# Attention scores from three 16-bit parts of queries and keys, with key tiles filled from scratch memory

### What is the reference?

```
h = _layernorm(x) * (1 + ca) + sa
qkv = h @ W_qkv + b_qkv
q, k, v = jnp.split(qkv, 3, axis=-1)          # each to (8, 16 heads, 512, 8)
scores = jnp.einsum('bhqd,bhkd->bhqk', q, k) / np.sqrt(DK)
scores = jnp.where(causal, scores, -jnp.inf)
attn = softmax(scores, axis=-1)
out = jnp.einsum('bhqk,bhkd->bhqd', attn, v)
x = x + ga * (out @ W_out + b_out)
```

### What does the change do?

Queries and keys are split into three bf16 parts (high, middle, low) in place of two 32-bit ones. The parts are laid out as six products of 8 rows, 48 rows for a head, and stored to scratch memory in that layout by six transfers for each batch, each of which writes every part twice. From there four transfers for each slot fill tiles of their own for every group: two heads share a query tile (rows 0 to 48 and 49 to 97), and the key tile of one head has its 48 rows and a row of ones, with zeros in the other rows, which are set once. The same tiles serve the pass for the maxima and the exact scores, so the masked copies of the keys go, and so do the separate bf16 copies. The maxima are transposed at once in place of four times. In the projection stage the low part moves to GpSimd and the middle part is a new ScalarE operation.

```diff
@@ -31,6 +31,9 @@
...
 S_ROW = HG * DK
+PIECES = 6
+KROWS = PIECES * DK
+QROWS = KROWS + 1
...
@@ -57,21 +60,24 @@
     step(nc.vector.tensor_tensor(root, root, half, ALU.mult))
-def load_own_queries(sp, keep, b, g):
-    for j in range(HG):
-        rows = slice(S_ROW * g + DK * j, S_ROW * g + DK * (j + 1))
-        sp.dma_start(keep["q_own"][rows, g, j, :], keep["q_bf"][rows, bass.ds(b * L, L)]).then_inc(keep["q_own_in"][g], 16)
-def load_pack(sp, keep, b, g):
-    par, src, cols = g % 2, slice(S_ROW * g, S_ROW * (g + 1)), bass.ds(b * L, L)
-    for slot, piece in ((1, "k_hi"), (2, "k_lo"), (3, "k_hi")):
-        sp.dma_start(keep["k_pack"][S_ROW * slot:S_ROW * (slot + 1), par, :], keep[piece][src, cols]).then_inc(keep["k_in"][par], 16)
-    for slot, piece in ((1, "q_hi"), (2, "q_hi"), (3, "q_lo")):
-        sp.dma_start(keep["q_pack"][S_ROW * slot:S_ROW * (slot + 1), par, :].bitcast(F32), keep[piece][src, cols])\
-            .then_inc(keep["q_in"][par], 16)
+def load_packs(sp, keep, b, g):
+    cols, landed = bass.ds(b * L, L), keep["packs_in"][g]
+    for odd in range(2):
+        start, heads = QROWS * odd, slice(HG * g + odd, HG * (g + 1), 2)
+        sp.dma_start(keep["k_own"][start:start + KROWS, g, odd:HG:2, :], keep["k_rows"][:, heads, cols]).then_inc(landed, 16)
+        sp.dma_start(keep["q_pack"][start:start + QROWS, g, :, :], keep["q_rows"][:, heads, cols]).then_inc(landed, 16)
+def store_pieces(sp, keep, b):
+    cols, done = slice(b * L, (b + 1) * L), keep["stored"][min(b, 1)]
+    pairs = ((slice(0, 1), slice(1, 3)), (slice(1, 2), slice(1, 3)), (slice(0, 3, 2), slice(0, 2)))
+    for n, both in enumerate(pairs):
+        for which, rows in enumerate((keep["k_rows"], keep["q_rows"][0:KROWS])):
+            slots = rows.rearrange("(s r) h t -> (r h) s t", r=DK)
+            sp.dma_start(slots[:, 2 * n:2 * n + 2, cols],
+                         keep["pieces"][:, which, both[which], cols].broadcast_to([128, 2, L])).then_inc(done, 16)
 def qkv_phase(nc, io, keep):
@@ -85 @@
-        q_hi, q_lo, k_hi, k_lo = (keep[n] for n in ("q_hi", "q_lo", "k_hi", "k_lo"))
-        q_bf, k_bf, v_all = keep["q_bf"], keep["k_bf"], keep["v_all"]
+        v_all = keep["v_all"]
+        hi, mid, lo = ([keep["pieces"][:, which, at, :] for which, at in places]
+                       for places in (((0, 0), (1, 1)), ((0, 1), (1, 2)), ((0, 2), (1, 0))))
+        rest, wqk, wqk_done = sb("rest", [128, 2, 2, L]), sb("wqk", [128, 2, D]), sem("wqk_done")
...
             v_aug = keep["v_aug"]
-            pool.dma_start(keep["head_mask"][:], io["head_mask"]).then_inc(set_in, 16)
-            pool.dma_start(one_rows[:], io["one_rows"]).then_inc(set_in, 16)
             pool.dma_start(keep["above"][:, L - 128:L], io["above"]).then_inc(set_in, 16)
-            nc.gpsimd.memset(keep["q_own"][:].bitcast(F32), 0.0)
-            nc.gpsimd.memset(keep["q_pack"][:].bitcast(F32), 0.0)
+            nc.gpsimd.memset(keep["q_pack"][:], 0.0).then_inc(packs_set, 1)
...
                 nc.gpsimd.memset(v_aug[:, :, :, :, part].rearrange("p a t j d -> p (a t j) d"), value)
-            nc.gpsimd.memset(keep["k_pack"][:], 0.0).then_inc(zeroed, 1)
-            pool.wait_ge(set_in, 48)
-            pool.wait_ge(zeroed, 1)
-            nc.gpsimd.tensor_scalar(keep["k_pack"][:].rearrange("p a n -> p (a n)"),
-                                    keep["k_pack"][:].rearrange("p a n -> p (a n)"), one_rows[:], None, ALU.add)\
-                .then_inc(packs_set, 1)
             nc.gpsimd.memset(keep["above"][:, 0:L - 128], 0.0)
+            pool.wait_ge(w_in, 48)
+            nc.gpsimd.tensor_copy(wqk[:].rearrange("c w (r h) -> c w r h", r=DK),
+                                  wqkv[:, 0:2 * D].rearrange("c (w h r) -> c w r h", w=2, r=DK)).then_inc(wqk_done, 1)
+            for odd in range(2):
+                nc.gpsimd.tensor_copy(keep["k_own"][:, :, odd:HG:2, :],
+                                      ident[:, None, None, QROWS * odd + KROWS:QROWS * (odd + 1)].broadcast_to([128, G, 2, L]))\
+                    .then_inc(packs_set, 1)
+            pool.wait_ge(set_in, 16)
             nc.gpsimd.tensor_copy(keep["above_bf"][:], keep["above"][:, L - 128:L])
-            pool.wait_ge(w_in, 48)
             nc.gpsimd.tensor_copy(keep["ident_bf"][:], ident[:])
-            with pool.Fori(0, NB) as b:
-                pool.wait_ge(hi_done, b * 2 + 1)
-                nc.gpsimd.tensor_copy(q_bf[:, bass.ds(b * L, L)], q_hi[:, bass.ds(b * L, L)]).then_inc(q_bf_done, 1)
+            for b in range(NB):
+                cols = slice(b * L, (b + 1) * L)
+                for which in range(2):
+                    pool.wait_ge(mid_done, 2 * b + which + 1)
+                    nc.gpsimd.tensor_tensor(lo[which][:, cols], rest[:, b % 2, which, :], mid[which][:, cols], ALU.subtract)\
+                        .then_inc(lo_done, 1)
...
@@ -142,19 +151,23 @@
...
             sp.wait_ge(packs_set, 1)
-            sp.wait_ge(q_bf_done, 1)
-            load_own_queries(sp, keep, 0, 0)
-            sp.wait_ge(lo_done, 1)
-            load_pack(sp, keep, 0, 0)
-            for g in range(1, G):
-                load_own_queries(sp, keep, 0, g)
+            sp.dma_start(keep["q_rows"][KROWS, :, :], keep["q_pack"][0:H, :, :, :]).then_inc(zero_rows_in, 16)
+            for b in range(NB):
+                sp.wait_ge(lo_done, 2 * b + 2)
+                store_pieces(sp, keep, b)
+                if b == 1:
+                    sp.wait_ge(packs_set, 3)
+                    sp.wait_ge(zero_rows_in, 16)
+                    sp.wait_ge(keep["stored"][0], 96)
+                    for g in range(G):
+                        load_packs(sp, keep, 0, g)
...
             act.dma_start(wqkv[:], io["wqkv"]).then_inc(w_in, 16)
-            act.dma_start(bias_qk[:], io["bias_qk"]).then_inc(w_in, 16)
+            act.dma_start(bias_qk[:], io["bias_qk"].rearrange("(h r) w -> r h w", r=DK)).then_inc(w_in, 16)
...
@@ -180,21 +193,20 @@
...
                 par, cols = b % 2, slice(b * L, (b + 1) * L)
-                act.wait_ge(q_done, b + 1)
-                nc.scalar.activation(q_hi[:, cols].bitcast(F32R), q_ps[par][:], ACT.Identity,
-                                     bias=bias_qk[:, 0:1]).then_inc(hi_done, 1)
-                act.wait_ge(k_done, b + 1)
-                nc.scalar.activation(k_hi[:, cols].bitcast(F32R), k_ps[par][:], ACT.Identity,
-                                     bias=bias_qk[:, 1:2]).then_inc(hi_done, 1)
+                for which, (done, acc) in enumerate(((k_done, k_ps), (q_done, q_ps))):
+                    act.wait_ge(done, b + 1)
+                    nc.scalar.activation(hi[which][:, cols], acc[par][:], ACT.Identity,
+                                         bias=bias_qk[:, 1 - which:2 - which]).then_inc(hi_done, 1)
...
                     modulate(b + 2)
-                act.wait_ge(hi_done, 2 * b + 2)
-                nc.scalar.activation(k_bf[:, cols], k_hi[:, cols], ACT.Copy)
...
                                      ACT.Copy).then_inc(v_copied, 1)
+                for which in range(2):
+                    act.wait_ge(rest_done, 2 * b + which + 1)
+                    nc.scalar.activation(mid[which][:, cols], rest[:, par, which, :], ACT.Copy).then_inc(mid_done, 1)
...
@@ -237,12 +249,12 @@
...
                 par, cols = b % 2, slice(b * L, (b + 1) * L)
-                dve.wait_ge(hi_done, 2 * b + 1)
-                nc.vector.scalar_tensor_tensor(q_lo[:, cols].bitcast(F32R), q_ps[par][:], bias_qk[:, 0:1],
-                                               q_hi[:, cols], ALU.add, ALU.subtract)
-                dve.wait_ge(hi_done, 2 * b + 2)
-                nc.vector.scalar_tensor_tensor(k_lo[:, cols].bitcast(F32R), k_ps[par][:], bias_qk[:, 1:2],
-                                               k_hi[:, cols], ALU.add, ALU.subtract).then_inc(lo_done, 1)
+                if b >= 2:
+                    dve.wait_ge(lo_done, 2 * b - 2)
+                for which, acc in enumerate((k_ps, q_ps)):
+                    dve.wait_ge(hi_done, 2 * b + which + 1)
+                    nc.vector.scalar_tensor_tensor(rest[:, par, which, :], acc[par][:], bias_qk[:, 1 - which:2 - which],
+                                                   hi[which][:, cols], ALU.add, ALU.subtract).then_inc(rest_done, 1)
...
@@ -289,10 +301,10 @@
...
                 if not first:
-                    pe.wait_ge(lo_done, b - 1)
+                    pe.wait_ge(rest_done, b * 2 - 2)
                     pe.wait_ge(v_copied, b - 1)
-                nc.tensor.matmul(q_ps[par][:], wqkv[:, 0:D], hT[:, par, :], start=True, stop=True).then_inc(q_done, 1)
-                nc.tensor.matmul(k_ps[par][:], wqkv[:, D:2 * D], hT[:, par, :], start=True, stop=True).then_inc(k_done, 1)
+                nc.tensor.matmul(k_ps[par][:], wqk[:, 1, :], hT[:, par, :], start=True, stop=True).then_inc(k_done, 1)
+                nc.tensor.matmul(q_ps[par][:], wqk[:, 0, :], hT[:, par, :], start=True, stop=True).then_inc(q_done, 1)
```

(94 more changed lines are left out.)

### What does the profiler show before the change?

How to read it: one execution, slowest core, us unless ns; L and a number is a source line. 1 busy time by engine, 2 the same in 40 slices (tenths; PEclk the granted TensorE clock), 3 DMA queues, 4 the chain that set the end, 5 groups by cost and what they waited for, 6 DMA issues and landing times. The chain is left out here.

```text
span 700.9 us, 15658 instructions
## 1 busy us (share of the span) xinstructions
PE 581.3 (83%) x4054; PEld 409.7 (58%) x4086; DVE 502.8 (72%) x1499; ACT 449.2 (64%) x818; POOL 362.0 (52%) x580
## 2 busy tenths in 40 slices
PE   3778999999999999999865580489999999999910
PEld 2443555555555555554465470468888888888810
DVE  6977888788888888888028898768766666666537
ACT  2662888888888888887720776545555555555543
POOL 6120666666666666665527100056666666666435
PEclk9995999999999999999995555589999999999965
DMA  5100222222222222222298920011111111111166
GB/s 161 29 3 23 55 78 77 79 80 81 82 76 82 76 82 77 81 79 73 80 248 224 336 82 0 0 43 46 47 47 45 45 45 45 45 45 47 31 184 187
DMA packets 52886, 56.84 MB, mean 81 GB/s; under 512 B 8576, under 2 KB 34560, under 8 KB 52848
## 3 DMA queue, kind: packets, MB, share of 16 engines
q1 hardware_dynamic: 46144, 43.80, 22.0%
q0 software_dynamic: 4640, 9.38, 4.9%
q10 hardware_dynamic: 2064, 3.21, 1.8%
HBM read 24.97 MB, written 17.50 MB: 61 GB/s over the span
## 5 line engine op out<-in xcount | busy, mean ns | idle before, releaser
L451 DVE CUSTOM_DVE_ANT_0 b_unused<-b_max_ps,above 128x512 f32<-128x512 f32 (+2 forms) x384 | 186.0, 512 | 55.6 <-PE b_max_ps L478 38.7
L642 POOL TENSOR_SCALAR_AFFINE_SELECT b_probs<-b_probs 128x256 f32<-128x256 f32 (+1 forms) x320 | 109.6, 362 | 122.3 <-ACT b_probs L592 89.6
L592 ACT ACTIVATE b_probs<-b_ab_ps 128x1024 f32<-128x1024 f32 x128 | 131.0, 1027 | 23.2 <-PE b_ab_ps L506 21.2
L478 PE MATMUL b_max_ps<-k_bf,q_own 128*128 (+4 forms) x481 | 120.3, 309 | 6.4 <-DVE b_row_max L451 3.8
L1252 POOL DMA_INDIRECT d_h<-h_rows,src x71 | 68.8, 969 | 89.0 <-POOLq L675 66.4
L1258 POOL DMA_INDIRECT y_rows<-d_y,dst x71 | 70.0, 985 | 54.5 <-DVE d_y L1425 54.5
L506 PE MATMUL b_ab_ps<-q_pack,b_k_own 128*128 128x512 f32 (+2 forms) x384 | 96.3, 359 | 0.7 <-ACT b_probs L592 0.7
L536 PE MATMUL b_o_ps<-b_probs,v_aug 128*32 128x512 f32 (+3 forms) x1024 | 94.8, 444 | 1.2 <-POOL b_probs L642 1.1
L478 PEld LDWEIGHTS b_max_ps<-k_bf,q_own 128*128 128x128 bf16 x512 | 42.5, 98 | 83.7 <-DVE b_row_max L451 71.3
L1411 DVE TENSOR_TENSOR d_g<-d_silu,d_ps 128x512 f32<-128x512 f32 x71 | 48.8, 688 | 44.7 <-PE d_ps L1294 23.0
L506 PEld LDWEIGHTS b_ab_ps<-q_pack,b_k_own 128*128 128x128 f32 x384 | 68.6, 192 | 13.4 <-issue 2.2
(11 more groups left out here) (210 smaller groups left out, 1121.8 us busy)
## 6 DMA issues: line engine op xcount, KB each, us to landing
sums<-out_T SPq DMA_DIRECT2D x32, 256.0 KB, 2.0
k_pack<-k_hi SPq DMA_DIRECT2D x64, 64.0 KB, 2.0
q_pack<-q_hi SPq DMA_DIRECT2D x64, 64.0 KB
w_lo<-in_w_T SPq DMA_DIRECT2D x4, 1024.0 KB, 8.9
d_y_both<-y_rows SPq DMA_DIRECT2D x16, 256.0 KB, 5.3
a_x<-in_x SPq DMA_DIRECT2D x4, 512.0 KB, 8.6
q_own<-q_bf SPq DMA_DIRECT2D x128, 8.0 KB
k_pack<-k_lo SPq DMA_DIRECT2D x32, 64.0 KB, 1.9
```

The source lines that it names most:

```text
L451: last = nc.vector.tensor_tensor_reduce(unused[:, at, c:c + n], max_ps[at][:, c:c + n], above[:, L - n:L], 1.0, -LOWEST, ALU.add, ALU.max, ...
L478: last = nc.tensor.matmul(bank[:, c:c + 128 * (i + 1)], q_own[:, gv, j, i * 128:(i + 1) * 128], k_bf[:, bass.ds(bv * L, 128 * (i + 1))], s ...
L592: nc.scalar.activation(probs[:, g % 2, j // 2, 1024 * (j % 2):1024 * (j % 2 + 1)], ab_ps[:, 1024 * (j % 2):1024 * (j % 2 + 1)], ACT.Exp, s ...
L642: nc.gpsimd.affine_select(out=p, in_=p, pattern=pattern, compare_op=ALU.is_ge, fill=0.0, base=0, channel_multiplier=-1).then_inc(masked, 1)
```

### What were the times without the change?

| | |
|---|---|
| time, median of 3 runs | 703.3 us (702.35 to 703.75) |
| the profiled execution | 702.77 us, span 700.9 us |
| TensorE busy | 581.3 us (83%) |
| VectorE busy | 502.8 us (72%) |
| ScalarE busy | 449.2 us (64%) |
| GpSimd busy | 362.0 us (52%) |
| transfers | 56.84 MB, mean 81 GB/s |

### What was expected?

The prediction took TensorE's stream to bound the attention loop, busy 99.40 of 100 us. It summed 703.3 - 23 (loop) + 13 (start) to about 694 us, made 695 by a little idle time at a lower clock; range 678 to 718.

### What happened to the run time?

New time over old: 1.0087, so slower.

The kernel takes 709.5 us (708.7 to 710.0, 4 runs) where the one before takes 703.4 us: a ratio of 1.0087, with a 95% interval of 1.007 to 1.0105. It is slower by 6.1 us. The profiled execution has a span of 707.7 us, against 700.9.

A forecast was written before the change was run, and what follows sets the result against it.

The forecast's parts named there:

- That the stores would delay the start: Start of attention: 12.6 MB of stores fill the transfer queue until about 79 us, adding 13 us.
- Where they would act: First maxima queue behind the stores, so slot 0 begins near 79 instead of 66.2 us.
- the 13 of the sum: Term added for the start of attention: slot 0 later by 13 us, in 703.3 - 23 + 13.
- The rate and the end of the stores: Stores at some 283 GB/s take 44 us from near 28 us; with the first loads, queue full until about 79 us.
- The gain in the loop: Attention slots: cheaper weight loads, fewer transposes and a shorter wait save 0.75 us of 8.8, 23 us over 31 slots.
- The way to a slower kernel that the prediction named: 1 KB packets at 200 GB/s, few exposed weight loads: 32 us at the start against 15 gained, 720 us.
- The chance of 0.32 for a slower kernel: Whole kernel: probability 0.32 of ending slower, against 0.62 for faster by over 0.2% and 0.06 for within 0.2%.

The follow-up runs named there:

- the kernel with halved stores: Against the changed kernel, each of the 48 stores writes its part once; six earlier 1 MB transfers of zeros fill the other copies: 700.8 us.

### Why was the prediction wrong?

The main cause of the measured outcome, 709.5 us against 703.4, is that the attention stage starts 26.0 us later: its first fill comes at 75.9 us and came at 49.9. The change writes 12.6 MB to scratch memory with 48 transfers, all issued by SyncE before the stage boundary. An issue took 0.38 us when no store was under way and 0.73 us when the transfer engines were full, about the time in which they move its 256 KB at 357 GB/s. So the last one ended at 75.46 us, 13 us after the last low part was made (62.6 us), and in these 13 us no engine computed. With the stores of three batches issued behind the boundary, the same bytes in all, the first fill came at 63.1 us and the kernel took 696.9 us. Of the 26.0 us the stores are 12.8 (75.9 to 63.1), two GpSimd casts 5.5 (63.1 to 57.6, when they too were replaced) and the rest of the projection stage 7.7. In the loop the kernel won 19.9 us back.

Point by point:

- **That the stores would delay the start: right. Where they would act: wrong, and this is the step that failed.** The prediction held up only the first exact scores, at 79 in place of 66.2 us, because the maxima queue behind the stores, and reckoned 13 us. It let the fills and row maxima that come ahead of them run beneath the stores. But they are in the next stage, which waits for SyncE to finish issuing. That prologue takes 16.4 us (75.9 to 92.3 us; before the change it was 49.9 to 66.2), and all of it came behind the stores: the exact scores began at 92.3 us, 26.1 us late. The start cost 26 us and not the 13 of the sum, which with this term put right gives 706 us, and with the loop's measured 19.9 us in place of 23 gives 709.4.
- **The rate and the end of the stores: close, by two errors that cancel.** The prediction had 283 GB/s from a DMA share of 0.29 at 82 GB/s, 44 us from 28 us on, and with the loads an end near 79 us (its own terms add up to 78). Full engines moved 357 GB/s, but the first store was issued at 32.1 us. The queue ran dry near 77 us. That the end came out right is luck. The Trainium skill, in "DMA: Bandwidth & Descriptors", section "Specifications", gives about 358 GB/s as the limit of a core's traffic with HBM. The 357 GB/s of these stores, which go in packets of 1 KB, are that number, but another run here went past it: the zeros written to the same scratch memory in packets of 8 KB, in the kernel with halved stores, ran at 412 to 435 GB/s (20 to 25 us). The measurement decides, so it is open what held the stores at 357.
- **The work moved to GpSimd: left out.** The prediction gave the casts of constants no price. Each of the two, 3.6 us long, held a VectorE operation of 0.17 us until it was done, and the first transposes came at 19.6 in place of 14.5 us. With a memset and small transfers in their place the two operations took 0.17 us and the kernel 703.6 us, 6.0 us less. The Trainium skill, in "SBUF — State Buffer", section "Who interferes with whom", says that VectorE and GpSimd share a pair of ports which one holds for a whole instruction, and that tensor_scalar in its fast mode and tensor_tensor with both inputs in this memory compete for it. The two operations held up here are a tensor_scalar and a tensor_tensor with both inputs in this memory. The trace doesn't show in which mode the first ran; both ended with the cast that ran beside them, which agrees.
- **The rest of the projection stage: not reckoned, and left open.** The low part was finished at 62.6 us where the stage had ended at 49.4. Of these 13 us the casts are 5.5. A normalizing operation of VectorE took 561 ns on average where it took 339, and stretched most while GpSimd subtracted; the middle part is new on ScalarE and stands in the chain ahead of the next batch. TensorE's granted clock is a further candidate: from 35 to 45 us it was 0.83 on average in the kernel with the late stores and without the casts, and 1.00 before the change. No run took these remaining 7.7 us apart.
- **The gain in the loop: the mechanism right, the size a little off.** The prediction took 0.75 us off a slot, 23 us in all. A slot went from 8.78 us (8 slots from 200.44 to 270.68 us) to 8.22 us (200.46 to 266.24 us), so 0.56 us less, which is 17.4 us over 31 slots. The loop gave back 19.9 us, and 2.3 of these lie at its end: from the last negated maxima but one to the last took 10.6 us before and 8.3 after. There ScalarE had waited 2.31 us for the transfer that brought the keys to be masked, a wait that went with the masked copies and that the prediction did not count. By the busy shares of TensorE its work in a slot fell from 8.73 to 8.05 us, 0.68 us. But its idle time rose from 0.05 to 0.17 us: the one transpose now waits for the exponential that frees its bank, 2.1 us in 13 slots, and that took a part back. This division is read from the two traces, not tested.

The way to a slower kernel that the prediction named was transfers of 1 KB at 200 GB/s together with small gains in the loop. That did not happen; the kernel became slower at 357 GB/s and with most of the gain in the loop. The chance of 0.32 for a slower kernel was therefore given for another reason than the one that made it slower.

### What carries over to other kernels?

Transfers that nobody in this stage waits for still lengthen it if the engine that issues them must get through its list before the stage ends; count their bytes at the full rate of the transfer engines against the length of the stage, add the issues that the last result of the stage sets off (six took 3.5 us here even on a queue that kept up), and issue the surplus behind the boundary, in the order in which it is needed. Before work is moved to an idle GpSimd, look at which VectorE operations run at that moment: one cast there can hold an operation twenty times shorter than itself. When a gain in a loop and a cost at its start are summed, follow the start up to the first result of the new stage and not only to the operation that the new data feeds.

### What did the runs show that was not expected?

- A GpSimd cast of 128x4096 from a broadcast f32 operand takes 3.6 us, and a VectorE operation on 8 columns waited up to 3.1 us for it. With a memset in its place another one took 4.22 in place of 0.17 us.
- Issuing a store of 256 KB costs SyncE 0.38 us when none is under way, 0.50 us behind the first ones and 0.73 us when the transfer engines are full. Stores of 128 KB cost 0.33 and, one behind the other, 0.45 us. A halved store also has half the packets, so the runs don't tell whether bytes or packets set the pace.
- Writes to the same scratch memory ran at 357 GB/s in packets of 1 KB and at 412 to 435 GB/s in packets of 8 KB.
- 4.7 MB of stores laid under the first three slots of attention cost them only 0.3 us: the maxima of these slots were 9.4, 7.7 and 8.3 us apart with the late stores (71.73, 81.13, 88.82, 97.12 us) and 9.4, 7.3 and 8.3 us in the changed kernel (84.92, 94.31, 101.65, 109.96 us).
